# Layer 1's values' product a slot later and from weight buffers, with reordered small work in a four-layer gated cross-attention kernel

## The diff under test

At the start, the split of block a0 moves from slot 2 to slot 4, and the gating of rows, the float mask and the gate weights' low part (phase 1 of `load`) from slot 1 to slot 9. In layer 1 phase 4 of each pair moves from the end of its slot to the beginning of the next, ahead of the next pair's turns, and `out1` is put at ranks of its own. The turned probabilities of a pair go to one buffer of the big weight ring instead of two of the three P buffers. The normalised keys of each batch's second chunk use a buffer of the H ring. In layer 2 the tokens' last two phases move ahead of other work of their slots (for the second chunk a slot earlier), and the ups of the mlp come first in their slots. Left out of the diff: a helper written out where it was called (the slots of what follows it stay as they were), and assertions in the planning.

```diff
...
             end = small(Job("router", 4, layer=layer, key=2 * layer + 1, c=c), s)
         return ready, end
 
-    small(Job("load", 2), 0)
+    small(Job("load", 2), 0, [0, 9])
     small(Job("context", 4), 1)
-    weights("a0", 0, 2)
+    weights("a0", 0, 4)
     small(Job("context0", 3), 5)
     for i, c in enumerate(chunks_of(0)):
         s = tokens(0, c, 2 + 2 * i, ("ln1g", "ln1b"), True)
...
                 put(at0 + h, 0.4, job, 1)
                 put(at0 + h + 1, 0.1, job, 2)
                 put(at0 + h + 1, 0.3, job, 3)
-                put(at0 + h + 1, 0.5, job, 4)
-            end = small(Job("out1", 2, tile=t, b=b), at0 + 2)
+                put(at0 + h + 2, 0.05, job, 4)
+            job, end = Job("out1", 2, tile=t, b=b), at0 + 5
+            put(at0 + 3, 0.15, job, 0)
+            put(at0 + 3, 0.7, job, 1)
         one, two = chunks_of(b)
         weights("f1_0", end - 8, end - 4)
         weights("f1_1", end - 6, end - 4)
...
             for p, (later, rank) in enumerate(((0, 0.4), (1, 0.5), (2, 0.2), (3, 0.1), (3, 0.3), (4, 0.6), (5, 0.05), (5, 0.55),
                                               (6, 0.8), (7, 0.75))):
                 put(s + i + (i // CT) + later, rank, job, p)
-        tokens(5, one, s + CT + 7)
-        tokens(5, two, s + TPB + 8)
+        for c, at in ((one, s + CT), (two, s + TPB + 1)):
+            job = Job("tokens", 3, key=5, c=c)
+            for p, (later, rank) in enumerate(((7, 1), (8, 0.3), (8, 0.52))):
+                put(at + later, rank, job, p)
         small(Job("context3", 4, b=b), s + 10)
         s += CT + 10
         for n, (i, c) in enumerate(((0, one), (1, one), (0, two), (1, two), (2, one), (3, one), (2, two), (3, two))):
             job = Job("mlp", 3, item=i, c=c, key=5)
-            for p, (later, rank) in enumerate(((0, 2), (1, 2), (3, 3))):
+            for p, (later, rank) in enumerate(((0, 0.02), (1, 0.02), (3, 3))):
                 put(s + 2 * n + later, rank, job, p)
         weights("m2u_0", s - 8, s - 3)
         weights("m2d_0", s - 6, s - 1)
...
                 j.region = at["keys1_region"]
                 j.ps, j.kv_done = small_banks.take(), raised("key_done")
                 j.v_at, j.raw, j.squared = raised("key_v_copied"), raised("key_copied_raw"), raised("key_squared")
-                j.kn, j.tn = qs_ring.take(), tn_ring.take()
-                j.kn_words = j.kn.it
+                j.kn, j.tn = (h_ring if j.tile // CT % CPB else qs_ring).take(), tn_ring.take()
+                j.kn_words = j.kn.it[3] if j.tile // CT % CPB else j.kn.it
                 j.ps.until(j.squared)
                 j.summed, j.pow = raised("key_summed"), raised("norm_pow")
             elif p == 1:
...
                     acc_free[i] = [j.exp[1]]
                 j.tn.until(j.normal[1])
             elif p == 2:
-                j.ps4, j.p_turned, j.pT, j.pT_at = [], [], [pT_ring.take(), p_ring.take(), p_ring.take()], []
+                j.ps4, j.p_turned, j.pT, j.pT_at = [], [], [pT_ring.take(), big_ring.take()], []
+                j.pT_words = [j.pT[1].it[3][:, r * 1024:(r + 1) * 1024] for r in range(2)]
                 for i in range(3):
                     j.ps4.append(small_banks.take())
                     j.p_turned.append(raised("p_turned"))
...
                 if j.h == 0:
                     j.q.ops = ops_ring.take()
                 j.pv = raised("values_done")
-                for i in range(3):
+                for i in range(2):
                     j.pT[i].until(j.pv)
                 j.q.pv = j.pv
 
...
                                 e.wait_ge(*j.pT_at[4])
                             kp = P if blk < TPB else KC
                             for r in range(2):
-                                src = j.pT[0].it[0:KC, r * P:(r + 1) * P] if blk == TPB else j.pT[1 + r].it[:, blk * P:(blk + 1) * P]
+                                src = j.pT[0].it[0:KC, r * P:(r + 1) * P] if blk == TPB else j.pT_words[r][:, blk * P:(blk + 1) * P]
                                 m = e.matmul(j.q.ops.it[64 * r:64 * r + 64, c * P:(c + 1) * P],
                                              V1[0:kp, blk, (2 * c + r) * 64:(2 * c + r + 1) * 64], src, start=blk == TPB and c == 0,
                                              stop=blk == TPB - 1, skip_group_check=True)
...
                         e.activation(j.pT[0].it[0:KC, 0:2 * P], j.ps4[0].it[0:KC, 0:2 * P], ACT.Copy).then_inc(j.pT_at[0][0], 1)
                         e.wait_ge(*j.p_turned[1])
                         wait_free(j.pT[1])
-                        e.activation(j.pT[1].it[:, 0:512], j.ps4[1].it[:, :], ACT.Copy).then_inc(j.pT_at[1][0], 1)
+                        e.activation(j.pT_words[0][:, 0:512], j.ps4[1].it[:, :], ACT.Copy).then_inc(j.pT_at[1][0], 1)
                     elif p == 3:
                         e.wait_ge(*j.p_turned[3])
-                        e.activation(j.pT[1].it[:, 512:1024], j.ps4[3].it[:, :], ACT.Copy).then_inc(j.pT_at[3][0], 1)
+                        e.activation(j.pT_words[0][:, 512:1024], j.ps4[3].it[:, :], ACT.Copy).then_inc(j.pT_at[3][0], 1)
 
                 elif kind == "out1":
                     if p == 0:
...
                         i = 2 if p == 2 else 4
                         e.wait_ge(*j.p_turned[i])
                         if p == 2:
-                            wait_free(j.pT[2])
-                        e.tensor_copy(j.pT[2].it[:, (p - 2) * 512:(p - 1) * 512], j.ps4[i].it[:, :]).then_inc(j.pT_at[i][0], 1)
+                            wait_free(j.pT[1])
+                        e.tensor_copy(j.pT_words[1][:, (p - 2) * 512:(p - 1) * 512], j.ps4[i].it[:, :]).then_inc(j.pT_at[i][0], 1)
 
                 elif kind == "out1":
                     if p == 0:
```

More of the change, by code:

```diff
@@ L295, in product_keys @@
         return e
[L297 to L300, removed]
     s = middle(0, f1)
@@ L304, in timeline @@
     s = product_keys(0, s, 13)
-    _, s = last_attention(0, s, 2)
+    for i, c in enumerate(chunks_of(0)):
+        e = tokens(6, c, s + i)
+    attend(3, 0, e, 2)
     s = middle(1, max(s, f2) + 4)
@@ L308, in timeline @@
     s = product_keys(1, s, 12)
-    ready, _ = last_attention(1, s, 2)
+    for i, c in enumerate(chunks_of(1)):
+        e = tokens(6, c, s + i)
+    ready, _ = attend(3, 1, e, 2)
     f4 = experts(3, 1, max(f3, ready), 0, EXPERTS)
@@ L635, in plan_tokens @@
                 xt_at[j.c] = (j.hi[1], j.lo[1])
+                at["key", j.c] = j.key
         def plan_out(j, n_e, w, p, first):
@@ L887, in plan_router @@
         def plan_router(j, p):
+            assert p > 1 or at["key", j.c] == j.key, "not the tokens of this layer"
             if p == 0:
@@ L1020, in plan_peer @@
         def plan_peer(j, p):
+            assert p > 1 or at["key", j.tile // CT] == j.key, "not the tokens of this layer"
             c = j.tile // CT
```

## What the kernel has to compute

```python
x: (2, 1024, 256)   ctx: (2, 77, 192)   mask: (2, 77)
# layer 0: LayerNorm(x); q = x1 Wq; k, v from ctx; 1 head;   ffn: 8 experts + 1 shared, top 2, gelu
# layer 1 attention (4 heads of 64, keys from x and ctx):
xn, ln = layernorm(x_ctx, ...), layernorm(latents, ...)
q = ln @ Wq.T
kv = concatenate([xn @ Wkv.T, ln @ Wlkv.T], axis=1)
attn = softmax(where(mask, (rmsnorm(q) * SCALE) @ rmsnorm(k).T, -max))   # 1024 x 1101 per head
out = (attn @ v) @ Wo.T + bo                            # ffn: 8 linear experts, top 2
# layer 2 attention (16 heads of 16): l2-normalised q and k, 77 keys, residual, LayerNorm
#   ffn: mlp silu(x Wg) * (x Wu) @ Wd, plus product-key experts
# layer 3: attention with 8 heads of 64, 77 keys;   ffn: 8 experts, top 2, gelu
```

## Where the time went without the edit

| | before |
|---|---|
| median of 3 runs | 3049.58 us (3047.15 to 3050.44) |
| the profiled execution, its span | 3051.41 us, 3049.6 us |
| TensorE busy | 2785.1 us (91%) |
| VectorE busy | 1933.6 us (63%) |
| ScalarE busy | 1310.7 us (43%) |
| GpSimd busy | 182.9 us (6%) |
| TensorE in 0 to 60 us | 26.34 us busy of 60 |
| TensorE in 640 to 780 us (layer 1's pairs, first batch) | 118.17 us busy of 140, VectorE 113.92 |
| TensorE in 930 to 970 us (layer 2's tail, first batch) | 27.28 us busy of 40, granted clock 0.74 |

### Profiler output for the unedited kernel

The page is one execution under the profiler, slowest core; times in us unless marked ns, Lnnn a source line. Parts: engine busy times, 40 slices in busy tenths (PEclk is TensorE's granted clock), DMA queues, the critical chain, the costliest instruction groups (busy, mean ns, idle before and its releaser), DMA issues.

```text
span 3049.6 us, 44660 instructions
## 1 busy us (share of the span) xinstructions
PE 2785.1 (91%) x16824; PEld 2351.4 (77%) x16824; DVE 1933.6 (63%) x4541; ACT 1310.7 (43%) x2160; POOL 182.9 (6%) x234
## 2 busy tenths in 40 slices
PE   5989999878887999999998788979999999999999
PEld 4888899755675888788886566658887878889998
DVE  5455444578776688878454676775988884543443
ACT  2456455444232434343443443233343434455554
POOL 1000000110022000000101110130000000000000
PEclk9899999899897999999999898989999999999999
DMA  2010111000010111101110000002010110011111
GB/s 89 21 35 29 35 49 63 27 1 1 25 34 20 70 35 42 35 28 49 35 41 1 15 1 19 29 18 77 28 35 28 42 49 22 16 62 49 42 49 42
DMA packets 33807, 105.87 MB, mean 35 GB/s; under 512 B 4220, under 2 KB 8931, under 8 KB 33213
## 3 DMA queue, kind: packets, MB, share of 16 engines
q1 hardware_dynamic: 33597, 103.02, 10.3%
HBM read 100.91 MB, written 2.10 MB: 34 GB/s over the span
## 4 chain that ended last, share of the span: by engine, by line
PE 70%; DVE 22%; issue 4%; ACT 3%; POOL 1%; SPq 0%; DMA 0%; DVEq 0%; ACTq 0%; POOLq 0%
PE wide L1101 12%; PE wide L1102 12%; PE wide L1103 11%; PE wide L1516 10%; PE bank L1116 5%; PE bank L1101 4%; PE bank L1103 3%; PE bank L1102 3%; DVE tiny L2183 2%; PE wide L1413 2%; DVE P L2427 2%; DVE MASK L2428 2%; DVE P L2436 1%; DVE MASK L2434 1%; PE bank L1601 1%
## 5 line engine op out<-in xcount | busy, mean ns | idle before, releaser
L1836 ACT ACTIVATE H_raw<-wide,cols 128x512 f32<-128x512 f32 x544 | 373.6, 688 | 860.0 <-PE wide L1103 859.2
L1516 PE MATMUL wide<-W_raw,H_raw 128*128 128x256 f32 x2176 | 520.9, 383 | 22.1 <-DVE X L2298 22.1
L1101 PE MATMUL wide<-XT_hi,W_hi 128*128 128x512 f32 x1088 | 476.9, 438 | 4.4 <-ACT H_raw L1836 2.2
L1516 PEld LDWEIGHTS wide<-W_raw,H_raw 128*128 128x128 f32 x2176 | 411.8, 191 | 87.4 <-issue 25.5
L1102 PE MATMUL wide<-XT_lo,W_hi 128*128 128x512 f32 x1088 | 430.8, 396 | 0.0
L1103 PE MATMUL wide<-XT_hi,W_lo 128*128 128x512 f32 x1088 | 428.8, 394 | 0.0
L2291 DVE TENSOR_TENSOR H_lo<-H_raw,H_hi 128x512 fp32r<-128x512 f32 x272 | 188.3, 692 | 242.6 <-ACT H_hi L1839 240.9
L1101 PE MATMUL wide<-W_hi,H_hi 128*128 128x256 f32 x1088 | 312.2, 287 | 2.9 <-DVE X L2298 2.9
L1102 PE MATMUL wide<-W_lo,H_hi 128*128 128x256 f32 x1088 | 311.8, 287 | 0.0
L1103 PE MATMUL wide<-W_hi,H_lo 128*128 128x256 f32 x1088 | 311.7, 287 | 0.0
L1103 PEld LDWEIGHTS wide<-XT_hi,W_lo 128*128 128x128 f32 x1088 | 206.6, 190 | 47.7
(11 more groups left out here) (290 smaller groups left out, 4997.2 us busy)
## 6 DMA issues: line engine op xcount, KB each, us to landing
W_raw<-in_blocks SPq DMA_DIRECT2D x136, 512.0 KB, 3.5
V_raw<-in_blocks SPq DMA_DIRECT2D x37, 512.0 KB, 3.7
X<-in_x SPq DMA_DIRECT2D x4, 512.0 KB, 7.4
V_whole<-in_up_embed SPq DMA_DIRECT2D x2, 1024.0 KB, 4.9
out<-X SPq DMA_DIRECT2D x4, 512.0 KB, 4.2
P<-in_ctxw SPq DMA_DIRECT2D x5, 256.0 KB, 5.8
rows<-in_rows SPq DMA_DIRECT2D x1, 1024.0 KB, 5.4
P<-in_ctxw SPq DMA_DIRECT2D x5, 128.0 KB, 6.1
```

The costliest lines, as they stand in the source:

```text
L1101: e.matmul(out, lh, rh, start=first, stop=False, skip_group_check=True)
L1516: m = e.matmul(out, raw[:, i * P:(i + 1) * P], j.wd[f // 4].hold.it[2][:, f % 4 * D:(f % 4 + 1) * D], start=f == 0 and i % 2 == 0, stop=f ...
L1836: e.activation(raw[:, :], j.ups[p].it[:, :], ACT.Gelu, bias=bias).then_inc(j.gelu[p][0], 1)
```

## On the chip

New time over old: 1.002, so close to no change.

| | before | changed |
|---|---|---|
| median | 3049.14 us (3038.28 to 3058.09, 20 runs) | 3057.49 us (3046.96 to 3059.61, 20 runs) |
| ratio | | 1.002, 95% interval 1.0011 to 1.003 |
| profiled execution, its span | 3051.41 us, 3049.6 us | 3057.16 us, 3054.9 us |

The changed kernel is slower by 8.35 us of medians. Its runs fall into two groups, six between 3046.96 and 3051.19 us, fourteen from 3052.59 to 3059.61 us, thirteen of them above 3057 us, so its median depends much on how many runs fall into each. The means (3048.85 and 3055.26 us) differ by 6.4 us, and the ratio of 1.002 stands for about 6 us. What makes the two groups is not shown; the profiled execution is of the upper one.

What follows compares the result with a forecast made beforehand. TensorE was taken as busiest, but waiting on VectorE and ScalarE chains where the change acts. Terms 4.5 + 8 + 4 + 7 = 23.5 us, cut to 20 us for queue losses, gave 3029.5 us, range 3012 to 3043 us.

Steps and rivals of the forecast that it cites:

- Layer 2's tail: Layer 2: turning tokens before the last tile's values brings the first ups 2 to 3 us forward; 3.5 us a batch, 7 in all.
- Layer 1's pairs: Layer 1's loop: moving the values' product fills its 1.38 us wait for VectorE's copy; 0.5 us per tile, 16 tiles, 8 us.
- the last slots: Each batch's last slots, TensorE full of router and token work: whole 1.38 us can count, 8 us more at best, 4 taken.
- The 0.54 us by which one turn in two came late: Layer 1's loop: work after the values' product let the next turn start at 660.97, 0.54 us after its normalised row.
- The rival that the forecast named: Layer 1: the product before the next turn joins the cycle, 1 us in each of 32 pairs, 3077 us; chance of slower 0.05.
- The start: Layer 0's start: splitting the weight block two slots later frees the first tokens' statistics; up to 5.7 us, 4.5 taken.
- the gating and mask work: At the start: this moved work falls into a stretch with room; no gain of its own was counted.

## Review

### Why the forecast of a faster kernel was wrong

**The main cause.** The median rose by 8.35 us where a fall of 20 us was forecast. The largest part, and the only one that the runs trace, is work that came too late for TensorE in layer 2. The change put the mlp's ups (the products with its up weights) first in their slots. With that, their activations also came first on ScalarE, ahead of the splitting of weight block m2d_1 (the second half of the mlp's down weights) into high and low parts, which the next down product needs. ScalarE issues in the order of the list. So the block, whose high part had been begun 4.17 us after the issue of its load, was begun after 6.88 us, and TensorE waited 3.83 us instead of 1.12 us, in each of the two batches (before 1011.77 us and 2093.80 us of the changed kernel's trace). A stretch at half clock followed, in which products of 256 columns took 0.41 us instead of 0.28 us. Wait and clock together made 4.2 us per batch, 8.4 us in all.

Three runs show it. With layer 2's part of the change alone the kernel took 3058.92 us beside 3050.3 us, and lost 4.2 us at the same two places. With the whole change but the ups' ranks put back it took 3044.93 us, 5.4 us under the kernel before. With the whole change, and only the two splitting phases of that block moved to the front of their slot, it took 3043.65 us beside 3047.38 us. In these last two the wait is 1.11 to 1.12 us and nothing is lost there.

In all of these traces the high part of the block begins right behind the work that the list puts ahead of it on ScalarE. The Trainium skill says the same of the queue ("PSUM — Partial Sum Buffer", "Engine vs sequencer instructions": ScalarE, VectorE and GpSimdE queues are strict FIFO); the traces agree.

**Layer 2's tail, forecast to gain 3.5 us a batch, 7 in all: the step that failed.** The forecast asked what TensorE would do sooner when tokens are turned early and the ups stand first. It put at nothing what the new rank overtakes in the slot on other engines, which cost 4.2 us a batch. It also sized the gain too high. The first up started at 951.70 us instead of 953.61 us, but the kernel was already 1.37 us ahead there, so only 0.5 us was won there and not 2 to 3 us. The early turn (936.63) waits 5.82 us for VectorE and now stands ahead of the last tile's values (939.81), and the projection behind them, for which TensorE had idled 6.22 us, comes at 946.82 us instead of 948.17 us, which is the lead of 1.37 us that the kernel already had.

```profile
936.63 1.97 PE L1124 MATMUL bank<-ident,P 128*128 128x128 f32 x8 [5.82 <-DVE P L1912]
...
939.81 1.08 PE L1385 MATMUL bank<-W_whole,V 77*32 77x128 f32 x16
...
946.82 0.55 PE L1109 MATMUL bank<-V_hi,OT_hi 128*128 128x256 f32 x1 [4.45 <-issue]
```

By the time before the late split the kernel was 2.30 us ahead, 0.9 us more than at the tail's beginning; in the second batch 1.4 us. The first of these shows nothing: over the same stretch the kernels with only the start and only layer 1's part changed, whose layer 2 has the order of before, gained 1.4 and 1.1 us. In the second batch the three kernels with the early ups gained 1.4 to 1.7 us and the other three between -0.1 and 0.2 us, so a gain of some 1.5 us from the early ups is likely there.

**Layer 1's pairs, forecast at 8 us and 4 more for the last slots: not found.** The second term that failed: the forecast took the 1.38 us for which the values' product waited on VectorE's copy for time that could be filled. With this part alone the kernel took 3049.13 us beside 3050.3 us, ratio 0.9995 (0.9984 to 1.0005). The wait was slack beside the chain of score, maximum, exponential and normalising: one tile, two pairs, took 19.19 us before (turns at 651.24 and 670.43 us) and 19.13 us after (640.55 and 659.68 us). Where the product had waited, the query projection now waits for the same copy, since it needs the PSUM bank which that copy frees, and every other turn waits 1.30 us for normalised rows.

```profile
640.55 0.41 PE L1124 MATMUL bank<-ident,SC 128*77 128x128 f32 x2 [1.30 <-DVE H_whole L2204]
...
647.40 0.36 PE L1109 MATMUL bank<-V_hi,XT_hi 128*128 128x256 f32 x1 [1.69 <-DVE W_whole L2210]
...
650.40 0.44 PE L1124 MATMUL bank<-ident,SC 128*77 128x128 f32 x2
...
659.68 0.41 PE L1124 MATMUL bank<-ident,SC 128*77 128x128 f32 x2 [1.30 <-DVE H_whole L2204]
```

The 0.54 us by which one turn in two came late did not go, as forecast, but became 0.71 us: at 650.40 us the turn comes 0.71 us after its normalised row (done at 648.95 + 0.74 us), because small work and the whole product now stand between. The rival that the forecast named, a product inside the cycle at 1 us per pair, did not come true either.

**The start, forecast at 4.5 us: borne out, and about right in size.** With only the start changed, the first tokens' statistics no longer wait for the weight block, the first projection of layer 0 came 5.35 us earlier, and the kernel took 3046.74 us beside 3050.3 us, ratio 0.9985 (0.9974 to 0.9996), 3.6 us. How much of it comes from the block's split and how much from the gating and mask work, which the forecast put at nothing and which also left VectorE's way, is not separated.

**What the sum makes.** The parts alone measured -3.6, -1.2 and +8.6 us, +3.9 us together, against +8.35 us for the whole by medians and 6.4 us by means; the intervals of the four (each about 3 to 4 us to either side) allow that they add up. The two 4.2 us places make 8.4 us, what layer 2's part alone costs. Each against the kernel before of its own session, the changed kernel stands at +8.35 us and the one with the split first at -3.7 us: 12.1 us between the medians, of which the two places explain 8.4. By means the two stand at +6.4 and -3.1 us, 9.5 us apart, so most of the rest is how the changed kernel's two groups of runs weigh in a median. What is left over is not traced to a row.

**Not shown to be a cause.** In the changed kernel's trace the linear experts of batch 1 lose 7 us between 746 and 828 us of the time before. The kernel with the ups' ranks put back has the same instructions in the same order up to there, and loses 4 us; so do layer 1's part alone and the kernel with the split first. Layer 2's part alone, which has the order of the kernel before up to there, loses 3 us, and the start alone none. These are the rows of this same stretch (its ends in each kernel's own time, its length, busy us of TensorE, its weight loads, VectorE, ScalarE and GpSimd, then TensorE's granted clock as a share), first of the kernel before:

```profile
746.00:828.00 82.00, 67.50 (x470) 52.64 (x469) 59.67 (x172) 27.30 (x60) 1.49 (x2) 0.90 0.08 24
```

of the kernel with the ranks put back, and of the changed kernel:

```profile
734.70:820.60 85.90, 71.65 (x469) 55.90 (x468) 59.32 (x172) 27.44 (x60) 1.49 (x2) 0.84 0.07 23
737.30:826.40 89.10, 74.96 (x470) 58.94 (x469) 59.32 (x172) 27.44 (x60) 1.49 (x2) 0.81 0.07 22
```

The last two execute the same instructions in the same order, and yet one took 3.2 us longer at a lower granted clock. So a difference of a few microseconds between two single traces at such a place proves nothing about an edit.

The loss of 3.3 us near 2683 us is unsettled. It is in the traces of the changed kernel, of layer 2's part alone and of the kernel with the split first, each with a stretch of 6.8 us at half clock, and in none of the other four, the kernel before among them. The first three are those with the ups' early ranks; but the kernel with the split first is no slower than the kernel before, and no run shows what brings the stretch about.

### What to carry to other kernels

When work is ranked ahead in a shared list, list everything in that slot that it overtakes, engine by engine, and above all the preparation that a later product of TensorE waits for; moving two phases of one weight block decided here whether the whole change lost or not. A wait of the busiest engine is worth nothing by its length alone: first ask which chain sets the cycle, and what next needs the buffer or bank which the same late copy frees. Try each part of a mixed change alone: here a gain of 3.6 us at the start hid behind a loss of 8.4 us that came from one line.

### What the runs showed of the hardware that was not expected

A TensorE wait that is 2.7 us longer cost 4.2 us, since a half-clock stretch followed it: after the wait of 3.83 us products of 256 columns took 0.41 us for some 3.4 us, while after the wait of 1.12 us they took 0.28 us throughout. This is the same in every trace: after all four waits of 3.83 us (two in the changed kernel, two in the one with layer 2's part alone) the granted clock is at half for some 3.4 us, and after none of the ten waits of 1.11 to 1.12 us in the five other traces. It falls late: the products took 0.28 us again for the first 1.0 us after the wait. The rows of two kernels for the 4 us around the wait and the 5 us that follow (the granted clock is the number before the last two), changed kernel:

```profile
1008.00:1012.00 4.00, 0.23 (x2) 0.26 (x3) 2.67 (x3) 1.58 (x2) 0.00 (x0) 1.00 0.02 6
1012.00:1017.00 5.00, 5.00 (x28) 4.87 (x28) 1.47 (x4) 0.00 (x0) 0.00 (x0) 0.66 0.01 3
```

and the kernel with the split first:

```profile
999.00:1003.00 4.00, 2.88 (x14) 2.14 (x13) 3.04 (x4) 2.15 (x3) 0.00 (x0) 1.00 0.68 273
1003.00:1008.00 5.00, 5.00 (x35) 4.59 (x35) 2.65 (x6) 1.32 (x2) 0.00 (x0) 1.00 0.01 3
```

TensorE was busy for 0.23 us of the first 4 us in the changed kernel and for 2.88 us in the other; the levels are 1.2 and 2.4 GHz. The Trainium skill ("TensorE: Matmul & The Clock Gate", "What's actually happening") says that the clock's default is the low level and that activity releases it; the fall after the longer idle time agrees. It also says there that the timing by which activity is judged is free-running and does not reset when the kernel starts. The linear experts of batch 1, the same instructions at a granted clock of 0.81 and 0.84, fit that, though two traces can't show it.
